# Attention masks on ScalarE and VectorE in two passes, in place of five passes on GpSimd

### Which function is being tuned?

```python
x = x + xattn(layernorm(x), ctx_2048, itok)      # 8 batches of 512 tokens, 1024 wide
x = x + moe(layernorm(x))
# within xattn:
kv_c, q_c = kv @ W_kvc, q @ W_dq                 # 1024 -> 256, 1024 -> 384
k_rope = rope(kv_c @ W_kr)
good = (k_ids <= qs) & (k_ids >= qs - LOOKBACK)  # qs: the query's segment number, LOOKBACK = 8
scores = jnp.where(good, scores, -1e30)
```

### Which lines change?

GpSimd only converts the token numbers (to 4 minus the number), writes the zero rows and the empty table at the start instead of the end, and issues the store of each mask. For each batch ScalarE makes |key - number + 4| in four 128x512 operations between its copies, and VectorE turns the 128x2048 result into the mask with one operation (greater than 4.5, times -1e30), ahead of the next batch's layer norm.

```diff
 @block.gpsimd
-    link(pool.memset(zeros[:], 0.0))
+    pool.memset(zeros[:], 0.0).then_inc(ids_ok, 1)
     pool.wait_ge(keys_in_ok, 32)
-    link(pool.tensor_copy(ids[:], ids_i[:]))
-    for b in range(B):
-        of_token = ids[:, b * LT:(b + 1) * LT].unsqueeze(2).broadcast_to(shape)
-        link(pool.tensor_tensor(off[:], keys[:].unsqueeze(1).broadcast_to(shape), of_token, ALU.subtract))
-        link(pool.tensor_scalar(inside[:], off[:], 0.0, float(-LOOKBACK), ALU.min, ALU.max))
-        link(pool.tensor_tensor(off[:], inside[:], off[:], ALU.subtract))
-        link(pool.tensor_tensor(inside[:], off[:], off[:], ALU.mult))
-        if b:
-            pool.wait_ge(mask_out, b * 16)
-        link(pool.tensor_scalar(mask[:], inside[:], 1.0, NEG, ALU.min, ALU.mult))
-        pool.dma_start(masks[b], mask[:]).then_inc(mask_out, 16)
+    pool.tensor_scalar(ids[:], ids_i[:], -1.0, LOOKBACK / 2, ALU.mult, ALU.add).then_inc(ids_ok, 1)
+    pool.wait_ge(ids_ok, 2)
     pool.dma_start(out[T:T + P, :], zeros[:]).then_inc(blanked, 16)
     pool.dma_start(x1n[T:T + P, :], zeros[:]).then_inc(blanked, 16)
     pool.dma_start(table.rearrange("(n p) c -> n (p c)", p=P),
                    pads_in.broadcast_to([SLOTS // P + 1, 2 * P])).then_inc(blanked, 16)
+    for b in range(B):
+        pool.wait_ge(mask_ok, b + 1)
+        pool.dma_start(masks[b], mask[:]).then_inc(mask_out, 16)
 @block.scalar
+    def distances(b):
+        if not isinstance(b, int) or b:
+            act.wait_ge(mask_ok, b)
+        for t in range(LT):
+            i = act.activation(away[:, t, :], keys[:], ACT.Abs, bias=ids[:, ds(b * LT + t, 1)])
+        i.then_inc(away_ok, 1)
...
         for n in range(CTX_FIRST):
             evacuate(b, DC + n)
+        distances(b)
         product(1, qc[0][:, 1, :])
 @block.vector
+    def penalties():
+        dve.wait_ge(away_ok, b + 1)
+        if not isinstance(b, int) or b:
+            dve.wait_ge(mask_out, b * 16)
+        dve.tensor_scalar(mask[:], away[:], LOOKBACK / 2 + 0.5, NEG, ALU.is_gt, ALU.mult).then_inc(mask_ok, 1)
...
         for n in range(CTX_FIRST, DC):
             evacuate(b, DC + n)
+        penalties()
         if ahead:
             moments(b + 1)
             normalise(b + 1)
```

More of the change, by code:

```diff
@@ L125, in compress @@
         ids_i, ids, keys = mem.sb("ids_i", [P, TT], I32), mem.sb("ids", [P, TT]), mem.sb("keys", [P, L])
-        off, inside = mem.sb("off", [P, LT, L]), mem.sb("inside", [P, LT, L])
+        away = mem.sb("away", [P, LT, L])
         mask, zeros = mem.sb("mask", [P, LT, L], BF16), mem.sb("zeros", [P, D])
@@ L153, in compress @@
         out_free = mem.sem("out_free")
-        keys_in_ok, mask_at, mask_out, blanked = (mem.sem(n) for n in ("keys_in", "mask_at", "mask_out", "blanked"))
+        keys_in_ok, ids_ok, mask_out, blanked = (mem.sem(n) for n in ("keys_in", "ids_ok", "mask_out", "blanked"))
+        away_ok, mask_ok = mem.sem("away_ok"), mem.sem("mask_ok")
         block = ctx.enter_context(nc.Block())
@@ L215, in _ @@
         def _(pool):
[L216 to L221, removed]
-            link(pool.memset(zeros[:], 0.0))
-            pool.wait_ge(keys_in_ok, 32)
-            link(pool.tensor_copy(ids[:], ids_i[:]))
-            shape = [P, LT, L]
-            for b in range(B):
-                of_token = ids[:, b * LT:(b + 1) * LT].unsqueeze(2).broadcast_to(shape)
-                link(pool.tensor_tensor(off[:], keys[:].unsqueeze(1).broadcast_to(shape), of_token, ALU.subtract))
-                link(pool.tensor_scalar(inside[:], off[:], 0.0, float(-LOOKBACK), ALU.min, ALU.max))
-                link(pool.tensor_tensor(off[:], inside[:], off[:], ALU.subtract))
-                link(pool.tensor_tensor(inside[:], off[:], off[:], ALU.mult))
-                if b:
-                    pool.wait_ge(mask_out, b * 16)
-                link(pool.tensor_scalar(mask[:], inside[:], 1.0, NEG, ALU.min, ALU.mult))
-                pool.dma_start(masks[b], mask[:]).then_inc(mask_out, 16)
+            pool.memset(zeros[:], 0.0).then_inc(ids_ok, 1)
+            pool.wait_ge(keys_in_ok, 32)
+            pool.tensor_scalar(ids[:], ids_i[:], -1.0, LOOKBACK / 2, ALU.mult, ALU.add).then_inc(ids_ok, 1)
+            pool.wait_ge(ids_ok, 2)
             pool.dma_start(out[T:T + P, :], zeros[:]).then_inc(blanked, 16)
@@ L269, in _ @@
                 evacuate(0, n)
+            act.wait_ge(ids_ok, 2)
             def trip(b, ahead):
@@ L979, in project_and_route @@
         names = ("consts_in", "wo_hi", "wo_lo", "split_hi", "split_lo", "acc_ok", "x1_ok",
-                 "stat_ok", "mv_ok", "var_ok", "sd_ok", "rstd_ok", "xn_ok", "xn_out", "tp_ok", "tp_out", "logit_ok",
+                 "norm_at", "var_ok", "sd_ok", "xn_ok", "xn_out", "tp_ok", "tp_out", "logit_ok",
                  "logit_out", "top_ok", "top_at_ok", "top_f_ok", "chosen_ok", "member_ok", "ntop_ok", "w8_ok", "winv_ok",
@@ L1209, in norm @@
                     o = dve.bn_stats(stats[:, n, :], buf[:, n * BANK:(n + 1) * BANK])
-                o.then_inc(sem["stat_ok"], 1)
-                dve.wait_ge(sem["stat_ok"], t + 1)
+                o.then_inc(sem["norm_at"], 1)
+                dve.wait_ge(sem["norm_at"], t * 3 + 1)
                 dve.sem_inc(sem["dve_at"], 1)
-                dve.bn_aggr(mv[:], stats[:].rearrange("p a s -> p (a s)")).then_inc(sem["mv_ok"], 1)
-                dve.wait_ge(sem["mv_ok"], t + 1)
+                dve.bn_aggr(mv[:], stats[:].rearrange("p a s -> p (a s)")).then_inc(sem["norm_at"], 1)
+                dve.wait_ge(sem["norm_at"], t * 3 + 2)
                 dve.tensor_scalar(var[:], mv[:, 1:2], EPS, None, ALU.add).then_inc(sem["var_ok"], 1)
                 dve.wait_ge(sem["sd_ok"], t + 1)
-                dve.reciprocal(rstd[:], sd[:]).then_inc(sem["rstd_ok"], 1)
-                dve.wait_ge(sem["rstd_ok"], t + 1)
+                dve.reciprocal(rstd[:], sd[:]).then_inc(sem["norm_at"], 1)
+                dve.wait_ge(sem["norm_at"], t * 3 + 3)
                 if not is_first(t):
```

### What does the profiler show before the change?

One profiled execution on the slowest core, in us unless ns is written; L12 is line 12 of the kernel. 1 busy time (PEld: TensorE's weight loads), 2 busy tenths in 40 slices (PEclk: granted clock), 3 DMA queues, 4 the chain that ended last, 5 costly groups with the idle time before them and its releaser, 6 DMA issues.

```text
span 6856.0 us, 124236 instructions
## 1 busy us (share of the span) xinstructions
PE 6592.9 (96%) x33628; PEld 5821.4 (85%) x33629; DVE 3584.7 (52%) x6630; ACT 2574.4 (38%) x4490; POOL 2271.3 (33%) x2039
## 2 busy tenths in 40 slices
PE   4989999999999999997999999999999999999998
PEld 3868888888888778886899999999999999999998
DVE  7657777777777644443444444443444444444442
ACT  2346666666666532221323232222323323332321
POOL 8210000000100013333444554454544545544453
PEclk8999999999999999998999999999999999999999
DMA  4642222212222143332545554554555545555553
GB/s 141 211 178 80 83 81 94 83 63 91 81 81 83 49 159 108 107 107 80 149 109 125 118 135 107 117 125 107 135 109 134 135 107 135 136 132 109 120 110 71
DMA packets 526344, 768.87 MB, mean 112 GB/s; under 512 B 217024, under 2 KB 352321, under 8 KB 526146
## 3 DMA queue, kind: packets, MB, share of 16 engines
q1 hardware_dynamic: 255330, 474.93, 20.4%
q0 software_dynamic: 110016, 292.17, 20.1%
q10 hardware_dynamic: 160928, 0.91, 1.3%
HBM read 527.10 MB, written 250.09 MB: 113 GB/s over the span
## 4 chain that ended last, share of the span: by engine, by line
PE 44%; DMA 2%; DVE 2%; issue 2%; ACTq 1%; ACT 1%; DVEq 0%; SPq 0%; POOL 0%; POOLq 0%
PE d_gate L60 5%; PE d_gate L62 5%; PE d_gate L61 5%; PE d_up L61 5%; PE d_up L60 5%; PE d_up L62 5%; PE d_yps L60 5%; PE d_yps L62 5%; PE d_yps L61 5%; DMA d_raw<-in_L_ffn_down_proj 2%; PE d_hturn L1559 1%; DVE d_w_lo L67 1%; ACTq L1383 1%; ACT d_w_hi L1474 1%; DVE d_xT_lo L67 1%
## 5 line engine op out<-in xcount | busy, mean ns | idle before, releaser
L1434 POOL DMA_INDIRECT d_x<-x1n,d_rows x1088 | 1118.8, 1028 | 365.1 <-issue 326.2
L1444 POOL DMA_INDIRECT out_rows<-d_y,d_slots x272 | 473.3, 1740 | 1475.0 <-issue 1392.1
L60 PE MATMUL d_gate<-d_w_hi,d_xT_hi 128*128 x2176 | 762.9, 351 | 66.1 <-DVE d_xT_lo L67 64.2
L61 PE MATMUL d_gate<-d_w_lo,d_xT_hi 128*128 x2176 | 739.0, 340 | 0.0
L62 PE MATMUL d_gate<-d_w_hi,d_xT_lo 128*128 x2176 | 738.9, 340 | 0.0
L60 PE MATMUL d_up<-d_w_hi,d_xT_hi 128*128 x2176 | 736.9, 339 | 0.0
L62 PE MATMUL d_up<-d_w_hi,d_xT_lo 128*128 x2176 | 736.9, 339 | 0.0
L61 PE MATMUL d_up<-d_w_lo,d_xT_hi 128*128 x2176 | 736.9, 339 | 0.0
L1490 ACT ACTIVATE d_xT_hi<-d_turned 128x512 fp32r<-128x512 f32 x544 | 313.8, 624 | 934.7 <-PE d_up L62 657.0
L60 PE MATMUL d_yps<-d_w_hi,d_hT_hi 128*128 x1632 | 648.6, 397 | 1.6 <-DVE d_hT_lo L67 1.6
L62 PE MATMUL d_yps<-d_w_hi,d_hT_lo 128*128 x1632 | 642.0, 393 | 0.0
(11 more groups left out here) (242 smaller groups left out, 15523.2 us busy)
## 6 DMA issues: line engine op xcount, KB each, us to landing
d_raw<-in_L_ffn_gate_proj SPq DMA_DIRECT2D x62, 768.0 KB, 5.2
d_raw<-in_L_ffn_up_proj SPq DMA_DIRECT2D x62, 768.0 KB
d_raw<-in_L_ffn_down_proj SPq DMA_DIRECT2D x62, 768.0 KB, 6.4
outT<-b_out SPq DMA_DIRECT2D x129, 256.0 KB, 2.0
c_raw<-outT SPq DMA_DIRECT2D x128, 256.0 KB, 5.0
b_qc_hi<-qcT_hi SPq DMA_DIRECT2D x32, 768.0 KB, 4.3
b_qc_lo<-qcT_lo SPq DMA_DIRECT2D x32, 768.0 KB, 5.8
d_tokens<-table ACTq DMA_DIRECT2D x1088, 0.5 KB
```

What stands on the lines that cost most here:

```text
L60: pe.matmul(out, lhsT_hi, rhs_hi, start=start, stop=False)
L61: pe.matmul(out, lhsT_hi, rhs_lo, start=False, stop=False)
L1434: pool.indirect_dma_start(xg[i % 2][:, n, :], None, x1n.rearrange("t (a d) -> (t a) d", a=QUARTERS), bass.IndirectOffsetOnAxis(rows[i][:, ...
L1444: pool.indirect_dma_start(out, bass.IndirectOffsetOnAxis(slots[i][:, 0:1].bitcast(U32), 0), y[i % 2][:], None, compute_op=ALU.add).then_in ...
```

### How long did it take before?

| What | Value |
|---|---|
| Time, median of 3 runs | 6856.96 us (6855.79 to 6868.24) |
| The profiled execution's own time | 6857.65 us |
| Its span in the profile | 6856.0 us |
| Mean granted TensorE clock | 0.986 of full speed |
| Busy: PE / DVE / ACT / POOL | 96% / 52% / 38% / 33% of the span |
| Start of the first transpose | 48.41 us |
| Last `compress` product's low part (`a_kr_lo`) starts | 408.58 us |

### Faster or slower?

Change in run time: -0.87%.

The changed kernel takes 6804.73 us (median of 4 runs, 6802.62 to 6808.24), the kernel before 6862.6 us in the same comparison (median of 4, 6855.79 to 6871.4). The ratio is 0.9913, with a 95% interval of 0.99 to 0.9925: the change saves some 58 us. The profiled execution of the changed kernel took 6805.49 us, its span is 6803.9 us.

What follows compares the result with a forecast made beforehand. TensorE was taken to bound the stage once GpSimd is quiet, with VectorE's queue the path ahead of the first product. From 6857 us, 68 us off and 4 us given back made 6793 us, between 6776 and 6810.

Steps and rivals of the forecast that it cites:

- 68 were forecast: Gain to be had in `compress` from quieting GpSimd: 23.2 us ahead of the first product and 44.9 us behind it.
- TensorE waits for VectorE while GpSimd works: From 62.7 to 200 us: TensorE misses VectorE, whose SBUF-only operations GpSimd stretches; normalising takes 5.2 us each, later 0.81.
- 23.2 us come off ahead of the first product: VectorE's queue there: normalising falls from 20.9 to 3.2 us, two low parts from 3.97 and 4.71 to 2.8 and 0.35.
- 44.9 us come off in the batches behind it: From 62.7 to 200 us: TensorE's 469 matmuls take 137.3 us, but 92.4 us at the later rate.
- the low clock went as forecast: From 62.7 to 200 us: the 0.84 granted clock follows TensorE's idle time and should mostly go too.
- so both fit under TensorE: Per batch, four ScalarE operations (2.4 us) and one VectorE operation (1.6 us) fit, by busy time from 200 to 400 us.
- I give back 4 us: Early zero and table writes meet the first loads, and first products still run at a low clock: 4 us lost.
- The way to a time that is not faster: Transfers, say, stretch VectorE; new work delays TensorE 4 us in each of 8 batches: 6889 us; chance of slower 0.02.

### Why was the prediction right, and what it missed?

The main cause of the 58 us: GpSimd's passes held VectorE up, and taking them off GpSimd freed it. VectorE's operations that have all their operands in SBUF waited for the whole GpSimd instruction under way, and TensorE waited for VectorE. This is shown from both sides. With the passes left out of the kernel before, the last stage began 72.2 us earlier (3159.3 against 3231.5 us). With them put back into the changed kernel on tiles that nothing reads, the time rose from 6805 to 6927 us, 1.0% over the kernel before. That it is a wait for one instruction, and no sharing of throughput, is shown by the same passes cut in four: GpSimd did the same work, in 201.5 instead of 172.9 us, and the kernel before fell from 6861 to 6823 us.

The prediction was 6793 us, between 6776 and 6810; measured were 6804.73 us. It forecast 64 us of gain, and there were 58. Taken at the last `a_kr_lo`, near the end of `compress`, the removal was worth 72.5 us (408.6 against 336.1 with the passes left out), where 68 were forecast, and the new work and the early writes took back 16.7 us (352.8 against 336.1), where 4 were forecast. That the time lies in the range is in part luck: these two errors point opposite ways. Point by point:

- That TensorE waits for VectorE while GpSimd works, and that the conflict lies between these two engines over SBUF: right. The prediction left open what kind of conflict; the traces show it, a VectorE operation that ends 0.54 us after GpSimd's instruction.
- That 23.2 us come off ahead of the first product: it was 25.9 us (62.7 to 36.8). The four normalising operations and the two low parts gave 17.9 + 1.7 + 4.3 = 23.9 us; 1.3 us more came from the variance operation (1.50 to 0.17 us), left out of the sum, and 0.6 us from the low parts of x behind them.
- That 44.9 us come off in the batches behind it, worked out from TensorE's matmuls per us beside GpSimd's passes and after them: that size was right for the removal alone. Without the passes it took 299.6 us from the first product to the last `a_kr_lo`, against 345.9 before, 46.3 less. The changed kernel took 316.0, 29.9 less. From 62.7 to 200 us the low clock went as forecast, from 0.84 to 1.00.
- The step that failed: "so both fit under TensorE", said of the new operations on ScalarE and VectorE because VectorE was busy 122 and ScalarE 72 of 200 us. ScalarE's did fit. VectorE's 1.21 us operation, cheaper than the 1.6 us it was priced at, did not: it stands in VectorE's order ahead of the next batch's normalising, for which TensorE was waiting soon after. The price is seven waits, 8.7 us. With the operation moved to a place where VectorE is idle these waits are gone, and the last stage starts 8.9 us earlier. With it moved only behind the normalising the time stayed at 6804.63 us, with seven waits of 0.9 us for the next low parts.
- "I give back 4 us", for the zero and table writes moved to the start and for the first products' low clock: too small. The writes in front of the first context load made it land in 16.5 instead of 7.5 us, and TensorE wait 5.4 us; around the end of that wait the granted clock was 0.50 for 6.8 us. With the writes in the middle of the stage both are gone, and the last stage starts 7.1 us earlier.
- The way to a time that is not faster, that transfers stretch VectorE's operations, did not come. Without the passes, and with the same transfers, the normalising took 0.81 us an operation from the start.

The two new costs, 8.9 and 7.1 us by the start of the last stage with one or the other moved, make 16.0 us; the change is 14.9 us behind the kernel before without passes at the same mark. The two moves were not run together.

### What carries over to other kernels?

Work that an otherwise idle engine does off the critical path isn't free when the engine shares a resource with one that is on it: look for operations of VectorE whose mean differs between stretches of one trace, and lay GpSimd's instructions beside them. If the work can't leave GpSimd, cut its instructions small, since the neighbour waits for one of them at a time: with 128x2048 passes cut into 128x512 pieces the kernel before gained 37.8 us, though GpSimd's passes took 201.5 instead of 172.9 us. And a share of busy time doesn't say whether a new operation fits: its place in the engine's order does, between what the bottleneck waits for, or in a gap.

### What did the runs show of the hardware that was not expected?

- The same subtraction of 128x512 took 0.69 us or 4.2 us beside GpSimd, by whether one of its inputs was in PSUM or both in SBUF (`a_qc_lo` 0.68, `a_kr_lo` 4.21 us in the kernel before).
- `bn_stats` (128x512, one SBUF input) took 0.68 us with GpSimd's passes and without. The memset of a 128x4 tile took 0.06 us in both too, while the `tensor_scalar` of a 128x4 tile took up to 2.15 us beside GpSimd and 0.17 without: a small operation is held up too, if it is of a kind that waits.
- A VectorE operation that meets GpSimd's last pass (128x2048 to bf16, 7.4 us) does not always wait to its end. In the timeline of the kernel before

```profile
128.20 7.41 POOL L237 TENSOR_SCALAR a_mask<-a_inside 128x2048 bf16<-128x2048 f32 x1
...
129.36 4.21 DVE L67 TENSOR_TENSOR a_kr_lo<-a_turned,a_kr_hi 128x512 fp32r<-128x512 f32 x1 [0.70 <-ACT a_kr_hi L298]
```

  the two-input subtraction ends at 133.57, 2.0 us ahead of the pass's recorded end at 135.61. In the kernel with the passes cut in four, five operations that began early in a piece of this last pass ended 0.77 us ahead of the piece's recorded end (`a_turned` from 128.30 to 129.28, the piece from 127.61 to 130.05). Yet a normalising operation beside a whole 7.4 us pass waited for its end (to 43.54, the pass to 43.00). So the rule of the whole instruction does not hold by the recorded ends for this pass, and no run isolates why; the records of GpSimd's spans are rough.
- 2 MB of zero and table writes, issued from GpSimd's queue at 21.6 to 23.7 us, went with a doubled landing time of a 2 MB load that was issued 8 us later (16.5 against 7.6 us with the writes moved away).
